# Router, ranks and token table among the input projections; a convolution and the first scan chunk among the expert tiles

### What does this kernel compute?

```python
xn = _layernorm(x, axis=-1)
s = _L0_attn_ref(xn, ...)      # the recurrent block
g = _silu(_L0_ffn_ref(xn, ...))  # the experts
x = x + s * g

# recurrent block
h = x * lax.rsqrt(mean(x * x) + RMS_EPS) * norm_scale
proj = h @ in_proj_w           # gate 512, ssm_in 512, dt 4, B 128, C 128
ssm_in = silu(conv4(ssm_in) + conv_bias)
dt = softplus(dt_raw + dt_bias)
y_ssd = _ssd_scan(A, B, C, dt, x_h) + D * ssm_in
return residual + (y_ssd * silu(gate)) @ out_proj_w

# experts: 8, of which each token takes 2; I = 704
probs, idx = lax.top_k(xt @ gate_w.T, 2)
for e in range(8):
    h = silu(xt @ fc1_w[e].T) * (xt @ fc2_w[e].T)
    y = y + comb[:, e:e + 1] * (h @ proj_w[e].T)
```

### What was edited?

The router's matmuls stand ahead of all projections, the ranks behind the third block and the table behind the twelfth. The second batch's blocks come in another order, with ssm last, and its convolution stands among the tiles (steps 7 to 22). Chunk 0 of the scan also stands among the tiles, and the chunks are 12 steps apart, starting at step 3. On VectorE the choice of experts and the placing of tokens stand ahead of the first batch's convolution, and the last part of dt's computation behind it. GpSimd's low part of w_in is made in two pieces, after the tokens are normalized. The memory map follows: `xg` lies with the scan's tiles, the table's tiles take the place of w_in and of `sT`, and `sil` has one buffer instead of two, with waits of ScalarE to match.

```diff
-PROJS = [("ssm", m) for m in range(NCH)] + [("B", 0), ("C", 0)] + [("gate", m) for m in range(NCH)]
+ROWS = [("B", 0), ("C", 0)]
+PROJS = [(0, k, m) for k, m in [("ssm", m) for m in range(NCH)] + ROWS + [("gate", m) for m in range(NCH)]]
+PROJS += [(1, k, m) for k, m in ROWS + [("gate", m) for m in range(NCH)] + [("ssm", m) for m in range(NCH)]]
+RANK_AFTER, TABLE_AFTER = 3, 12
...
-    z += [(-2, "PE", "X", 0), (-1.9, "ACT", "X", 0), (-8, "PE", "table", 0), (-6.9, "DVE", "table", 0)]
+    z += [(-2, "PE", "X", 0), (-1.9, "ACT", "X", 0)]
+    for m in range(NCH):
+        z += [(7 + 4 * m, "POOL", "tap", m), (8 + 4 * m, "DVE", "taps", m), (10 + 4 * m, "ACT", "xs", m)]
...
-        o = a + (9.5 if c else 13.5)
+        o = a + 9.5
...
-CHUNK_AT = [-10] + [4 + 13 * c for c in range(NT - 1)]
+CHUNK_AT = [3 + 12 * c for c in range(NT)]
...
-                TT(hT_lo[:, c, cs], hT[:, c, cs], hT_hi[:, c, cs].bitcast(F32), ALU.subtract).then_inc(lo_done, 1)
+                STT(out=hT_lo[:, c, cs], in0=bank[k][:, :], scalar=col("norm_scale", c), in1=hT_hi[:, c, cs].bitcast(F32),
+                    op0=ALU.mult, op1=ALU.subtract).then_inc(lo_done, 1)
...
-                dve.wait_ge(pr_full, BATCH * len(PROJS))
+                dve.wait_ge(w_lo_done, 2)
...
-            for b in range(BATCH):
-                if b:
-                    choose_experts()
...
+            choose_experts()
             place_tokens()
             ask_table()
+            taps(0, 0)
+            taps(0, 1)
+            take_table()
+            taps(0, 2)
+            taps(0, 3)
+            finish_dt()
+            dve.wait_ge(pr_full, len(PROJS))
+            vec.memset(hE[0:TAIL, :, FULL * P:HC * P], 0.0).then_inc(pad_zero, 1)
...
+            for n, (b, kind, m) in enumerate(PROJS):
+                cs = slice(b * HALF, (b + 1) * HALF)
+                bk = bank[2 + n % 6]
+                if kind == "ssm" and b:
+                    silu_xs(0, m)
+                act.wait_ge(pr_full, n + 1)
...
-                    if n > 1:
-                        act.wait_ge(hE_done, 2 * n - 2)
-                    actv(sil[:, u, 0:4 * P], bank[0][:, :], ACT.Silu).then_inc(sil_done, 1)
+                    if n > 0:
+                        act.wait_ge(hE_done, 2 * n - 1)
+                    actv(sil[:, 0:4 * P], bank[0][:, :], ACT.Silu).then_inc(sil_done, 1)
...
-            GT(w_in_lo[:, :, :], w_in_sb[:, :, :], w_in_hi[:, :, :].bitcast(F32), ALU.subtract).then_inc(w_lo_done, 1)
+            gp_.wait_ge(xn_ready, NT)
+            for ns in (slice(DI, PROJ), slice(0, DI)):
+                GT(w_in_lo[:, :, ns], w_in_sb[:, :, ns], w_in_hi[:, :, ns].bitcast(F32), ALU.subtract).then_inc(w_lo_done, 1)
...
+            pe.wait_ge(lo_done, 2)
...
+            pe.wait_ge(xnT_ready, KC * BATCH)
+            pe.wait_ge(dtb_taken, NT)
+            for t in range(NT):
+                for c in range(KC):
+                    ins = mm(bank[1][:, t * E:(t + 1) * E], xnT[:, c, t * P:(t + 1) * P],
+                             par[:, PARAMS["gate_w"][0] + c * E:PARAMS["gate_w"][0] + (c + 1) * E], start=c == 0, stop=c == KC - 1)
+            ins.then_inc(route_full, 1)
...
+            for n, (b, kind, m) in enumerate(PROJS):
...
+                if kind == "gate":
+                    pe.wait_ge(w_lo_done, 2)
...
+                if n + 1 == RANK_AFTER:
+                    count_ranks()
+                elif n + 1 == TABLE_AFTER:
+                    make_table()
```

More of the change, by code:

```diff
@@ L260, in layered_kernel @@
         w_out_sb = Map(weights_at)("w_out_sb", [P, NCH, C])
-        table = Map(hT_at)
+        table = Map(both.at)
+        lanes = table("lanes", [P, NT * 2, P])
         reached = table("reached", [P, NT * 2, NJ + 1])
[L263 to L266, removed]
+        assert table.at <= both.at + sized([P, KC, PROJ], F32)
+        flat = sT[:, :, :].rearrange("p k n -> p (k n)")
+        in_tile = flat[:, 0:NT * 2 * NJ].rearrange("p (r j) -> p r j", j=NJ)
+        sel = flat[:, NT * 2 * NJ:NT * 2 * NJ * 4].rearrange("p (r i j) -> p r i j", i=3, j=NJ)
         def counted(t):
@@ L276, in layered_kernel @@
         scan = Map(both.at)
+        xg = scan("xg", [P, XR, C])
         decay_in = scan("decay_in", [P, NH, P])
@@ L294, in layered_kernel @@
         rp4 = turns[:, :, :].rearrange("p i (t h d) -> p i t h d", t=TB, h=4)
-        assert scan.at <= hT_at
-        tiles = Map(hT_at)
-        xg = tiles("xg", [P, XR, C])
+        tiles = Map(scan.at)
         xgT = tiles("xgT", [P, 2, KC, P])
-        sil = tiles("sil", [P, 2, HC * P])
+        sil = tiles("sil", [P, HC * P])
         hE = tiles("hE", [P, 2, HC * P])
         y_row = tiles("y_row", [P, 2, C])
-        assert tiles.at <= weights_at
+        assert tiles.at <= hT_at + 2 * KC * T * 4
         weights = Map(weights_at)
@@ L496, in expert_back @@
                     "a b q n -> (a b q) n")).then_inc(back_in[s], 16)
-            sp.wait_ge(w_lo_done, 2)
+            sp.wait_ge(w_lo_done, 3)
             sp.wait_ge(owner_ready, 1)
@@ L503, in _ @@
                     expert_back(j)
-            sp.wait_ge(pr_full, BATCH * len(PROJS))
+            sp.wait_ge(pr_full, len(PROJS))
             sp.dma_start(wsg[:, :, :], w_sign).then_inc(l1_in, 16)
@@ L679, in _ @@
             then(vec.memset(chosen[:, NT, :], 0.0))
+            vec.memset(ptl[0:TAIL, :, :], 0.0).then_inc(pad_zero, 1)
             dve.wait_ge(pool_ready, 5)
@@ L711, in _, with finish_dt @@
             TS(d, u, -1.0, None, ALU.add).then_inc(dt_asked, 1)
[L712 to L724, removed]
+            def finish_dt():
+                dve.wait_ge(dt_given, 3)
+                dve.wait_ge(dt_asked, 2)
+                then(TS(az, d, 0.0, None, ALU.is_equal))
+                then(TT(d, d, az, ALU.add))
+                then(TT(lg, lg, az, ALU.add))
+                then(TT(lg, lg, z, ALU.mult))
+                then(vec.reciprocal(u, d))
+                then(TT(lg, lg, u, ALU.mult))
+                then(TS(v, v, 0.0, None, ALU.max))
+                then(TT(dt, v, lg, ALU.add))
+                dve.wait_ge(dt_given, 1)
+                then(TS(a_neg[:, :], a_neg[:, :], -1.0, None, ALU.mult))
+                TT(la, dt, a_neg[:, :].unsqueeze(1).to_broadcast([P, NT, NH]), ALU.mult).then_inc(dt_ready, 1)
             def choose_experts():
@@ L802, in take_table, with taps @@
                 vec.tensor_copy(to_row[:, :], spare_f[:, :]).then_inc(rows_ready, 1)
-            for b in range(BATCH):
-                if b:
-                    choose_experts()
[L807 to L817, removed]
+            def taps(b, m):
+                n = b * NCH + m
+                cs = slice(b * HALF, (b + 1) * HALF)
+                dve.wait_ge(conv_start, n + 1)
+                if n == 0:
+                    dve.wait_ge(ones_ready, 2)
+                for j in range(TAPS - 1):
+                    ins = STT(out=xs[:, m, cs], in0=ssm[:, m, j:j + SEQ], scalar=col("conv_w", m * TAPS + j),
+                              in1=xs[:, m, cs], op0=ALU.mult, op1=ALU.add)
+                    ins.then_inc(conv_done, 1)
+                    dve.wait_ge(conv_done, (TAPS - 1) * n + j + 1)
+            choose_experts()
             place_tokens()
             ask_table()
+            taps(0, 0)
[6 more added lines that the diff above has]
+            vec.memset(hE[0:TAIL, :, FULL * P:HC * P], 0.0).then_inc(pad_zero, 1)
             def scan_front(c):
@@ L885, in _ @@
                 u = n % 2
[L886 to L890, removed]
+                if op == "taps":
+                    taps(1, n)
                 elif op == "H2":
+                    if n == 0:
+                        dve.wait_ge(pad_zero, 2)
                     dve.wait_ge(sil_done, 2 * n + 1)
@@ L895, in _ @@
                         dve.wait_ge(row_full, n - 1)
-                    TT(hE[:, u, 0:4 * P], sil[:, u, 0:4 * P], bank[1][:, :], ALU.mult).then_inc(hE_done, 1)
+                    TT(hE[:, u, 0:4 * P], sil[:, 0:4 * P], bank[1][:, :], ALU.mult).then_inc(hE_done, 1)
                 elif op == "H3":
                     dve.wait_ge(sil_done, 2 * n + 2)
-                    TT(hE[:, u, 4 * P:5 * P], sil[:, u, 4 * P:5 * P], bank[2][:, P:2 * P], ALU.mult)
-                    TT(hE[TAIL:P, u, 5 * P:6 * P], sil[TAIL:P, u, 5 * P:6 * P], bank[2][TAIL:P, 2 * P:3 * P],
+                    TT(hE[:, u, 4 * P:5 * P], sil[:, 4 * P:5 * P], bank[2][:, P:2 * P], ALU.mult)
+                    TT(hE[TAIL:P, u, 5 * P:6 * P], sil[TAIL:P, 5 * P:6 * P], bank[2][TAIL:P, 2 * P:3 * P],
                        ALU.mult).then_inc(hE_done, 1)
@@ L1093, in _ @@
             actv(a_neg[:, :], cols("A_log"), ACT.Exp).then_inc(dt_given, 1)
+            act.wait_ge(w_out_in, 16)
+            actv(w_out_hi[:, :, :], w_out_sb[:, :, :], ACT.Copy).then_inc(w_hi_done, 1)
             act.wait_ge(dt_asked, 1)
             actv(dts[:, 2, :, :], dts[:, 1, :, :], ACT.Exp).then_inc(dt_given, 1)
+            act.wait_ge(diff_ready, 1)
```

(138 more changed lines are left out.)

### What does the profiler show before the change?

How to read it: one execution, slowest core, us unless ns; L and a number is a source line. 1 busy time by engine, 2 the same in 40 slices (tenths; PEclk the granted TensorE clock), 3 DMA queues, 4 the chain that set the end, 5 groups by cost and what they waited for, 6 DMA issues and landing times.

```text
span 801.7 us, 13334 instructions
## 1 busy us (share of the span) xinstructions
PE 711.0 (89%) x4535; PEld 623.3 (78%) x4536; DVE 489.5 (61%) x1023; ACT 417.4 (52%) x1043; POOL 398.9 (50%) x450
## 2 busy tenths in 40 slices
PE   0996799999999998068788999999999999999996
PEld 0885689989988997056577888888888888888874
DVE  7896333432323423476746777777777787777764
ACT  3643234133232331335746667777667766677663
POOL 3311323341332321122958777786777877777560
PEclk9997799999999999579999999999999999999998
DMA  4106678888777850525423333222332222222001
GB/s 156 53 1 199 199 232 263 252 264 254 250 245 244 239 162 21 143 47 199 94 64 99 73 86 79 57 64 67 80 86 63 63 64 70 73 73 67 1 1 52
DMA packets 101860, 96.21 MB, mean 120 GB/s; under 512 B 50593, under 2 KB 72033, under 8 KB 101665
## 3 DMA queue, kind: packets, MB, share of 16 engines
q1 hardware_dynamic: 99584, 89.33, 38.5%
q0 software_dynamic: 2208, 6.03, 2.4%
HBM read 69.24 MB, written 9.31 MB: 98 GB/s over the span
## 4 chain that ended last, share of the span: by engine, by line
PE 63%; DVE 12%; POOL 9%; ACT 7%; issue 6%; DMA 2%; SPq 1%; POOLq 1%; DVEq 0%; ACTq 0%
PE bank L1601 14%; PE bank L1468 7%; PE bank L1633 7%; PE bank L1464 7%; PE bank L1469 7%; PE bank L1470 7%; POOL prob L1426 5%; ACT prob L1244 3%; PE bank L1724 3%; PE bank L1725 2%; DVE nmax L994 2%; POOL q_lo L1438 2%; ACT kv_hi L1251 2%; DVE o_lo L1007 1%; POOL wq_lo L1406 1%
## 5 line engine op out<-in xcount | busy, mean ns | idle before, releaser
L1426 POOL TENSOR_TENSOR prob<-prob,rinv 128x128 f32<-128x128 f32 (+3 forms) x256 | 177.9, 726 | 102.0 <-DVE rinv L999 102.0
L1244 ACT ACTIVATE prob<-bank,nmax 128x512 f32<-128x512 f32 (+3 forms) x256 | 133.4, 529 | 45.7 <-DVE nmax L994 44.2
L1003 DVE TENSOR_TENSOR kv_lo<-bank,kv_hi 128x512 fp32r<-128x512 f32 x160 | 110.0, 688 | 51.9 <-ACT kv_hi L1251 51.0
L1251 ACT ACTIVATE kv_hi<-bank 128x512 fp32r<-128x512 f32 x160 | 96.3, 602 | 77.9 <-PE bank L1464 77.9
L1601 PEld LDWEIGHTS bank<-xgT,wm 128*128 128x128 f32 x920 | 110.3, 194 | 5.0 <-issue 3.3
L1601 PE MATMUL bank<-xgT,wm 128*128 128x128 f32 x920 | 113.1, 278 | 0.5 <-ACT xgT L1155 0.5
L1464 PE MATMUL bank<-cst,prob 128*128 128x128 f32 x640 | 97.9, 276 | 3.1 <-POOL prob L1426 1.2
L994 DVE TENSOR_REDUCE nmax<-bank 128x1 f32<-128x512 f32 (+2 forms) x192 | 91.2, 502 | 11.0 <-PE bank L1727 10.4
L1468 PE MATMUL bank<-kv_hi,v_lo 128*128 128x128 f32 (+3 forms) x256 | 93.1, 364 | 0.3 <-DVE kv_lo L1003 0.3
L1724 PE MATMUL bank<-kT,qT 128*128 128x512 f32 (+3 forms) x256 | 82.3, 327 | 11.9 <-ACT prob L1244 6.3
L1392 POOL DMA_INDIRECT y_rows<-y_row,to_row x23 | 23.8, 1036 | 129.0 <-DVE y_row L868 97.5
(11 more groups left out here) (303 smaller groups left out, 1527.5 us busy)
## 6 DMA issues: line engine op xcount, KB each, us to landing
wm<-in_w_moe SPq DMA_DIRECT2D x23, 1280.0 KB, 5.8
wm<-in_w_moe SPq DMA_DIRECT2D x23, 640.0 KB, 5.6
qT<-q_hi SPq DMA_DIRECT2D x124, 64.0 KB, 2.0
qT<-q_lo SPq DMA_DIRECT2D x124, 64.0 KB, 2.0
k_exp<-k_rows SPq DMA_DIRECT2D x56, 64.0 KB, 2.0
wtl<-in_w_moe_tail SPq DMA_DIRECT2D x46, 64.0 KB, 5.4
gy<-y_rows SPq DMA_DIRECT2D x8, 256.0 KB, 4.6
wq_raw<-in_w_qkv SPq DMA_DIRECT2D x32, 64.0 KB, 2.5
```

The source lines that it names most:

```text
L1003: TT(p_lo[:, b_, :], bank[2 + b_ % 2][:, :], p_hi[:, b_, :].bitcast(F32), ALU.subtract).then_inc(plo_done, 1)
L1244: ins = actv(prob[:, i % 2, h, POFF[j]:POFF[j] + (j + 1) * P], bk[:, at:at + (j + 1) * P], ACT.Exp, bias=nmax[:, i % 2, h, j:j + 1], accum ...
L1251: actv(p_hi[:, b_, :], bank[2 + b_ % 2][:, :], ACT.Copy).then_inc(phi_done, 1)
L1426: ins = GT(seg, seg, rinv[:, i % 2, k, j:j + 1].to_broadcast([P, (j + 1) * P]), ALU.mult)
```

### How fast was the old version?

| what | value |
|---|---|
| time, median of 3 runs | 808.24 us (805.51 to 808.94) |
| the profiled execution's own time | 803.47 us |
| its span | 801.7 us |
| PE busy | 711.0 us, 89% |
| DVE / ACT / POOL busy | 489.5 / 417.4 / 398.9 us |
| PE busy in 60 to 100 us, granted clock | 26.76 of 40 us, 0.74 |
| PE busy in 72.4 to 79.6 us (the table's 32 matmuls, 7.11 us), clock | 7.16 us, 0.50 |
| PE busy in 88.7 to 100 us, clock | 11.30 us, 0.85 |
| PE busy in 100 to 300 us, clock | 198.6 us, 1.00 |
| PE busy in 308 to 335 us, clock | 9.96 us, 0.74 |

### Did it help?

Faster: a run takes 3.2% less time than it did.

| | before | after |
|---|---|---|
| time, median of 4 runs | 806.88 us (803.22 to 808.94) | 780.61 us (779.74 to 781.48) |
| ratio, 95% interval | | 0.9683 [0.9657, 0.9709] |
| the profiled execution's time, span | 803.47, 801.7 us | 780.78, 779.0 us |
| first transposes without a break | 20.00 us | 13.43 us |
| end of the last projection | 60.3 us | 64.76 us |

The forecast was 789.5 us in a range of 780 to 800; the time lies 9 us under the forecast and 0.6 us inside the range, and one of the four runs (779.74 us) lies outside it. The two profiled executions differ by 22.7 us, the medians by 26.3: the profiled run of before is one of its faster ones.

The account below looks back on a forecast made before the run. TensorE was taken as the bound except in one 28 us hole. The terms -21 (hole) + 8 (tiles) - 4 (start) = -17, with 1 to 2 us from the first tiles' clock -18.5, gave 789.5 us, range 780 to 800.

Parts of the forecast that it names:

- The hole: Between last projection and first expert tile: of 28 us, 7.5 stay for ranks, table and waiting; about 21 us removed.
- the eight projections behind the table: After the table is asked, eight projections remain, about 11 us, enough for its copy and the gather.
- The start: At the kernel's start: holding GpSimd's split of w_in back until the normalizations are done gains about 4 us.
- the 8 us given back among the tiles: Among the expert tiles: 6 us for the first chunk's TensorE work and 2 us for second-batch taps, lost again.
- Chunk 0's work: The first scan chunk's TensorE work, moved from the hole to among the tiles: at most 7.4 us, taken as 6.
- The taps: Among the tiles: second-batch taps on VectorE delay a tile's product, costing 2 us more.
- a term of its own of 1 to 2 us: At the first expert tiles: they no longer run at a reduced clock, a gain of 1 to 2 us.
- The way to a slower kernel: In-order VectorE and GpSimd queues hold back 23 tiles by about 1 us each, giving 812 us; slower 0.05.

### Why was the prediction right in its direction and main cause, and 9 us too high?

The main cause of the measured outcome is the emptied hole between the last input projection and the first expert tile. Before, 28.4 us lay between them, in which ranks, slot computations on VectorE, table and gather followed one another; after, 1.6 us. With ranks and table alone put back behind all projections the kernel took 804.56 us, against 780.61 with them placed and about 806 before the change. Nine tenths of the gain hang on that one placement.

**The hole: 21 us predicted, 21.4 measured.** The prediction took the 28 us, left ranks (1.8) and table (3.6 at full clock) on TensorE, and allowed 2 us for the way into the first tile and a wait for the ranks. In the profile 28.4 - 1.6 = 26.8 us went from the hole, and 1.9 + 3.5 us came back among the projections. The two waits that returned when ranks and table were put back, 10.2 us for VectorE and 8.4 us for the gather, are what the projections now cover. That the eight projections behind the table, 11.2 us, would cover its copy and the gather was right.

**The start: 4 us predicted, 2 to 5 by the runs, 0.9 between the two profiles, by a way that was told only in part.** The prediction said that GpSimd's split of w_in slows VectorE's normalizations and that holding it back gives 4 us. Taking that hold-back out of the changed kernel cost 3.9 us by the medians (784.52 us) and 2.3 us by the ratios to the kernel before (0.9712 against 0.9683, intervals overlapping), with the tiles starting 3.1 us later. But holding it back is not enough. Added alone to the kernel before, it gave nothing (ratio 1.0013 [0.9993, 1.0034]), since the split then met the next VectorE instruction that reads two SBUF operands: one of the four that make hT_lo took 6.1 us instead of 0.69. Only with hT_lo made from the PSUM bank as well did it pay, ratio 0.9939 [0.9918, 0.9959], or 4.9 us; and with hT_lo made from SBUF again in the changed kernel the time was 784.75 us instead of 780.61. The longest of the first eight normalizations of the kernel before (shortest, median and longest in ns):

```profile
L691 DVE TENSOR_SCALAR xs<-x_tok,mv,sv x8: 400/406/5698, 12.0 to 19.5; 128x256 f32<-128x256 f32 x8
```

The prediction didn't speak of hT_lo, though the diff had it.

The Trainium skill, in the page "SBUF — State Buffer", section "Who interferes with whom", says that the pair of SBUF ports which VectorE and GpSimd share is held for a whole instruction, that VectorE takes it in a two-port mode, or with two SBUF inputs where GpSimd reads SBUF too, and that an instruction with at most one SBUF input outside those modes stays free of it. For hT_lo the traces agree: from SBUF 6.1 us beside a split of 6.5 us, from the bank 0.75 us each beside the same split. The normalization took 5.7 us instead of 0.41 beside a split of 5.8 us. It has one tensor from SBUF, so by the rule only a two-port mode can have exposed it; the section names `tensor_scalar`, its form, among those that can enter one, but no trace here shows the mode. One such meeting is left in the changed kernel: dt's first addition, of two SBUF operands, takes 1.98 us instead of 0.19 beside GpSimd's split of w_out of 2.35 us, and no engine waits for it.

Of the 6.6 us by which the transposes run earlier, the rest is lost in two places. ScalarE, which writes sT and hT_hi one after the other (0.58 us each), paces the next step, so that dt's matmuls start 5.1 us earlier. And in the changed kernel TensorE's granted clock is 0.50 (1.2 GHz) from 26.5 to 33.1 us: router and first blocks take 3.3 us more than at 2.4 GHz. The profiled run of the kernel before has no such stretch, so between the two profiles only 0.9 us of the start is left at the end of the projections: 60.3 us before, 5.4 us of ranks and table added, against 64.8 us after.

**The step that failed: the 8 us given back among the tiles.** The prediction charged 6 us for chunk 0's matmuls, and 2 us for the second batch's taps on VectorE. Measured, the tiles' stretch did not grow; it shrank, from 227.57 to 226.18 us. The terms:

- Chunk 0's work costs 4.1 us, not 6. With chunk 0 put back ahead of the tiles their stretch was 4.1 us shorter. The prediction had divided all that was not an expert matmul, waits included, by seven chunks, and had not seen that chunk 0's output rows (12 matmuls of 0.12 us, 1.4 us) already stood among the tiles. A chunk at the start of a batch also has no state before it and so 8 matmuls (0.9 us) fewer than the others.
- The last chunk's output rows left: with the new spacing they come behind the last tile, at 293.70 us, in a gap of 26.5 us that waits for the experts' rows. That is 1.4 us off the stretch and free where they are.
- The taps cost nothing. VectorE has 9.5 us more work in the stretch and TensorE is still busy in 226.16 of 226.18 us; before it waited 1.45 us there.
- The first tiles run at full clock, since TensorE no longer idles ahead of them: (1 - 0.85) x 11.34 = 1.7 us. This the prediction had, as a term of its own of 1 to 2 us.

4.1 - 1.4 - 1.45 - 1.7 = -0.45, and the stretch gives -1.4; 1 us is left without a cause.

Corrected, the sum for the profiled executions is -21.4 (hole) - 0.9 (start) - 1.4 (tiles) + 1.0 (layer 1, which the change doesn't touch and whose length goes from 457.7 to 460.3 us over the eight profiles) = -22.7 us, the difference of the spans. The terms forecast were -21, -4, +6.5 and 0, in sum -18.5: the tiles brought 7.9 us more than forecast, the start 3.1 us less.

That sum explains 4 of the 9 us. The other 5 lie in the starting point: the forecast was counted down from the median of 808.2 us, while its rows came from an execution of 803.5 us. The runs of the kernel before spread from 803.0 to 809.7 us, and they come in groups. Of its 32 runs beside the six other kernels, eight took 803.0 to 804.4 us at a mean granted clock of 0.958, and twelve took 807.9 to 809.0 us at 0.954. The missing part of the clock times the span is 33.7 us for the first and 37.1 us for the second; the difference of 3.4 us is the size of the loss at half clock that is described at the end. So the slower runs probably had this loss; no trace of one was kept. That the time fell inside the range at all, by 0.6 us, was luck.

**The chunk's place is a gain of its own, but only with the hole filled.** With chunk 0 ahead of the tiles the changed kernel took 786.06 us: its chain through GpSimd, VectorE and ScalarE then delays the first tile by 9.8 us. Before the change it lay in the hole, where TensorE waited for the table and the gather in any case. The prediction priced the move as a loss; in a kernel whose hole is gone, it avoids a loss of 5 to 5.5 us.

**The way to a slower kernel** that the prediction named, in-order queues that hold back each tile by 1 us, did not come: TensorE waits for no other engine in the tiles. The convolution's place, the closer spacing of the chunks and the single `sil` buffer were not tried alone; that they are free is read from that profile.

### What carries over to other kernels?

Here a serial chain of small steps with a gather at its end was worth nearly its whole length, as it stood between two dense stages. It was had by splitting it at its matmuls and setting each piece so many blocks of dense work apart as its vector part lasts; other work that had been hidden in the hole had then to move into the next dense stage, where it cost only its matmuls. Price such a move by the matmuls of the piece itself, counted in the trace, not by the remainder of a stage divided by its pieces. Count a forecast down from the execution whose rows gave its terms. When one engine's long instruction is moved away from a collision, look at what it meets at its new place: here the move paid only together with an operand taken from PSUM.

### What did the runs show of the hardware that was not expected?

A busy TensorE lost its clock. In seven of the eight traces the granted clock falls to 0.50 during the router's 32 matmuls of 8 columns or up to 1.1 us behind them, with at most 0.5 us of idle time just ahead of them; the eighth has the same matmuls. After the change:

```profile
24.40:26.50 2.10, 2.10 (x19) 2.10 (x19) 2.03 (x2) 0.00 (x0) 1.80 (x1) 0.97 0.04 8
26.50:29.50 3.00, 3.00 (x16) 3.00 (x15) 0.55 (x3) 0.23 (x1) 0.00 (x0) 0.50 0.00 0
29.50:33.10 3.60, 3.60 (x10) 2.83 (x10) 3.30 (x32) 1.16 (x2) 0.00 (x0) 0.50 0.00 0
```

With the late split alone on the kernel before, the router's matmuls stand between two batches of projections, at 43.86 us, and the fall is there too:

```profile
43.86:47.90 4.04, 4.04 (x33) 4.04 (x33) 3.76 (x5) 2.27 (x5) 0.00 (x0) 0.84 0.00 0
47.90:53.00 5.10, 5.10 (x12) 3.95 (x13) 3.77 (x32) 1.12 (x2) 0.77 (x1) 0.50 0.00 0
```

Only in the profiled run of the kernel before, with the same matmuls from 42.66 us on, did the clock stay at 1.00. The fall costs 1.7 us in four of the traces and 3.4 us in the other three (the missing part of the clock times the length of the stretch). Whether these matmuls bring it isn't shown: no run took them away or changed them, and the one trace without the fall has them too.

In the two traces in which TensorE had first waited 4.4 and 4.6 us for VectorE, those with the late split and hT_lo from SBUF, the clock fell once more and earlier, to 0.50 for 3.4 us around dt's matmuls (from about 26.1 and 25.0 us), at a cost of about another 1.7 us each.
